# Second attention of a two-layer block: a step function of the scores built from byte patterns and 32-bit exclusive-or

## The diff under test

All four edges now set or clear bits in a byte. Three edges are VectorE thresholds that write 0 or a pattern to a byte plane (`steps8`); the top edge is one sign pass of ScalarE that writes -1, 0 or 1 as a signed byte, masked with its pattern by a bitwise and. The planes are combined by exclusive-or on 32-bit words, four bytes at a time, so such a pass goes over 512 words instead of 2048 elements. The multiply-and-max pass reads the result as unsigned bytes, in units of 0.05. The second sign pass of ScalarE is gone. The tiles `steps8`, `top8`, `flipped` and `mult8` are views of the buffers that were there. The core of the diff:

```diff
-BAND_STEPS = (2.0, 7.0, 2.5)
-BAND_BASE = 6.0
-BAND_UNIT = 0.1
+BAND_FLIPS = (4, 18, 10, 54)
+BAND_FLIP_BASE = 52
+BAND_UNIT = 0.05
...
+        steps8 = band[:, 0:2, :].rearrange("p b t -> p (b t)").bitcast(U8).rearrange("p (k s) -> p k s", k=4)
+        steps32 = band[:, 0:2, :].rearrange("p b t -> p (b t)").bitcast(I32).rearrange("p (k s) -> p k s", k=4)
+        top8 = [sign[:, u, 0, :].bitcast(I8)[:, 0:S] for u in range(2)]
+        top32 = [sign[:, u, 0, :].bitcast(I32)[:, 0:S // 4] for u in range(2)]
...
-            def sign_part(u, edge, a, b):
-                return nc.scalar.activation(sign[:, u, edge, a:b], scores[:, u, a:b], ACT.Sign,
-                                            bias=edge_bias[:, edge:edge + 1], scale=SCALE1)
+            def top_sign(u):
+                return nc.scalar.activation(top8[u], scores[:, u, :], ACT.Sign, bias=edge_bias[:, 1:2], scale=SCALE1)
...
-                    if scores_too:
+                    if scores_too and h == 0:
                         act.wait_ge(s1_ready, j * HALVES + 3 * HALVES)
-                        ins = sign_part(u, h, 0, S)
+                        top_sign(u).then_inc(signs_ready, 1)
...
-            def lower_bands(u, a, b):
-                for k in range(2):
-                    last = nc.vector.tensor_scalar(band[:, k, a:b], scores[:, u, a:b], BAND_EDGES[k] / SCALE1,
-                                                   BAND_STEPS[k], ALU.is_ge, ALU.mult)
+            def lower_steps(u, a, b):
+                for k in range(3):
+                    last = nc.vector.tensor_scalar(steps8[:, k, a:b], scores[:, u, a:b], BAND_EDGES[k] / SCALE1,
+                                                   float(BAND_FLIPS[k]), ALU.is_ge, ALU.mult)
...
-                nc.vector.tensor_tensor(band_sum[:, 0, :], band[:, 0, :], band[:, 1, :], ALU.add)
+                nc.vector.scalar_tensor_tensor(out=flipped[:, 0, :], in0=steps32[:, 0, :], scalar=flip_base,
+                                               in1=steps32[:, 1, :], op0=ALU.bitwise_xor, op1=ALU.bitwise_xor)\
+                  .then_inc(dve_chain, 1)
...
+                dve.wait_ge(dve_chain, at + 2)
+                nc.vector.tensor_tensor(flipped[:, 1, :], flipped[:, 0, :], steps32[:, 2, :], ALU.bitwise_xor)\
+                  .then_inc(dve_chain, 1)
                 if not first:
                     dve.wait_ge(signs_ready, j)
-                nc.vector.tensor_tensor(band[:, 2, :], sign[:, u, 0, :], sign[:, u, 1, :], ALU.add)\
-                  .then_inc(dve_chain, 1)
...
-                nc.vector.tensor_scalar(band_sum[:, 1, :], band[:, 2, :], step, start,
-                                        ALU.mult, ALU.add).then_inc(dve_chain, 1)
+                nc.vector.scalar_tensor_tensor(out=mult32, in0=top32[u], scalar=top_flip, in1=flipped[:, 1, :],
+                                               op0=ALU.bitwise_and, op1=ALU.bitwise_xor).then_inc(dve_chain, 1)
...
-                nc.vector.tensor_tensor(mult[:, :], band_sum[:, 0, :], band_sum[:, 1, :], ALU.add)\
-                  .then_inc(dve_chain, 1)
...
-                nc.vector.tensor_tensor_reduce(out=probs[:, u, :], in0=mult[:, :], in1=s, scale=1.0,
+                nc.vector.tensor_tensor_reduce(out=probs[:, u, :], in0=mult8, in1=s, scale=1.0,
```

More of the change, by code:

```diff
@@ L14 @@
 BF16 = mybir.dt.bfloat16
+U8 = mybir.dt.uint8
+I8 = mybir.dt.int8
+I32 = mybir.dt.int32
 LN_EPS = 1e-5
@@ L171, in build @@
         a3 = sb("a3", [2 * H3, 2, C])
+        top_flip = BAND_FLIPS[3] * 0x01010101
+        flip_base = BAND_FLIP_BASE * 0x01010101
+        steps8 = band[:, 0:2, :].rearrange("p b t -> p (b t)").bitcast(U8).rearrange("p (k s) -> p k s", k=4)
+        steps32 = band[:, 0:2, :].rearrange("p b t -> p (b t)").bitcast(I32).rearrange("p (k s) -> p k s", k=4)
+        top8 = [sign[:, u, 0, :].bitcast(I8)[:, 0:S] for u in range(2)]
+        top32 = [sign[:, u, 0, :].bitcast(I32)[:, 0:S // 4] for u in range(2)]
+        flipped = band_sum[:, 0, :].bitcast(I32).rearrange("p (k s) -> p k s", k=2)
+        mult8 = mult[:, :].bitcast(U8)[:, 0:S]
+        mult32 = mult[:, :].bitcast(I32)[:, 0:S // 4]
         warm = sb("warm", [P, 1])
@@ L694, in attend_act @@
                       .then_inc(p1T_ready, 1)
-                    if scores_too:
+                    if scores_too and h == 0:
                         act.wait_ge(s1_ready, j * HALVES + 3 * HALVES)
-                        ins = sign_part(u, h, 0, S)
+                        top_sign(u).then_inc(signs_ready, 1)
                     for step, n in meanwhile[h]:
                         step(n)
-                if scores_too:
-                    ins.then_inc(signs_ready, 1)
             for h in range(HALVES):
@@ L705, in _ @@
             act.wait_ge(s1_ready, 2 * HALVES)
-            sign_part(1, 0, 0, S)
+            top_sign(1).then_inc(signs_ready, 1)
             fetch_kv(len(KV_JOBS) - 1)
             exponentiate(0, 0)
-            sign_part(1, 1, 0, S).then_inc(signs_ready, 1)
             attend_act(0, 0, exp=False)
@@ L1030, in _, with top_step @@
             BLINKS = 4
-            def lower_bands(u, a, b):
-                for k in range(2):
-                    last = nc.vector.tensor_scalar(band[:, k, a:b], scores[:, u, a:b], BAND_EDGES[k] / SCALE1,
-                                                   BAND_STEPS[k], ALU.is_ge, ALU.mult)
-                return last
[L1041 to L1044, removed]
+            def lower_steps(u, a, b):
+                for k in range(3):
+                    last = nc.vector.tensor_scalar(steps8[:, k, a:b], scores[:, u, a:b], BAND_EDGES[k] / SCALE1,
+                                                   float(BAND_FLIPS[k]), ALU.is_ge, ALU.mult)
+                return last
+            def top_step(u, a, b):
+                nc.vector.tensor_scalar(top8[u][:, a:b], scores[:, u, a:b], BAND_EDGES[3] / SCALE1,
+                                        float(BAND_FLIPS[3]), ALU.is_lt, ALU.mult)
             def bands(j, slot, at, i=None, t=None, g=None):
@@ L1052, in bands @@
                         dve.wait_ge(s1_ready, h + 1)
-                        upper_steps(u, h * HALF, (h + 1) * HALF)
-                        last = lower_bands(u, h * HALF, (h + 1) * HALF)
+                        top_step(u, h * HALF, (h + 1) * HALF)
+                        last = lower_steps(u, h * HALF, (h + 1) * HALF)
                     last.then_inc(dve_chain, 1)
@@ L1057, in bands @@
                     dve.wait_ge(s1_ready, j * HALVES + HALVES)
-                    lower_bands(u, 0, S).then_inc(dve_chain, 1)
+                    lower_steps(u, 0, S).then_inc(dve_chain, 1)
                 if t == 0:
@@ L1068, in bands @@
                     nc.vector.bn_stats(st[:, 3 * T + t, :], attended[:, t, :]).then_inc(bn_done, 1)
+                dve.wait_ge(dve_chain, at + 2)
+                nc.vector.tensor_tensor(flipped[:, 1, :], flipped[:, 0, :], steps32[:, 2, :], ALU.bitwise_xor)\
+                  .then_inc(dve_chain, 1)
                 if not first:
                     dve.wait_ge(signs_ready, j)
-                nc.vector.tensor_tensor(band[:, 2, :], sign[:, u, 0, :], sign[:, u, 1, :], ALU.add)\
-                  .then_inc(dve_chain, 1)
-                dve.wait_ge(dve_chain, at + 2)
+                dve.wait_ge(dve_chain, at + 3)
                 if i is not None:
                     dve.wait_ge(bn_done, i + 1)
-                step, start = (1.0, BAND_BASE - 2 * BAND_STEPS[2]) if first else (BAND_STEPS[2], BAND_BASE)
-                nc.vector.tensor_scalar(band_sum[:, 1, :], band[:, 2, :], step, start,
-                                        ALU.mult, ALU.add).then_inc(dve_chain, 1)
+                nc.vector.scalar_tensor_tensor(out=mult32, in0=top32[u], scalar=top_flip, in1=flipped[:, 1, :],
+                                               op0=ALU.bitwise_and, op1=ALU.bitwise_xor).then_inc(dve_chain, 1)
                 if i is not None:
@@ L1082, in bands @@
                         last.then_inc(stats_ready, 1)
-                dve.wait_ge(dve_chain, at + 3)
-                nc.vector.tensor_tensor(mult[:, :], band_sum[:, 0, :], band_sum[:, 1, :], ALU.add)\
-                  .then_inc(dve_chain, 1)
                 dve.wait_ge(dve_chain, at + 4)
```

## The program it belongs to

```python
def sps_pro(x):
    xn = jax.nn.sigmoid(x)
    mult = jnp.where(xn > 0.95, 2.0, jnp.where(xn > 0.85, 1.5,
           jnp.where(xn < 0.1, 0.1, jnp.where(xn < 0.25, 0.3, 1.0))))
    return x * mult
q, k, v = jnp.split(jnp.einsum('bsd,de->bse', x, W_qkv) + b_qkv, 3, axis=-1)
attn = jnp.einsum('bsd,btd->bst', q, k) * 8 ** -0.5
attn = jax.nn.softmax(sps_pro(attn), axis=-1)
out = jnp.einsum('bst,btd->bsd', attn, v)
```

## The kernel as it stood

| what | value |
|---|---|
| the profiled execution: its own time, which is its span | 394.4 us |
| busy over the span: TensorE, VectorE, ScalarE, GpSimd | 352.6, 309.5, 257.0, 75.0 us |
| busy from 250 to 300 us: TensorE, VectorE, ScalarE | 46.90, 47.66, 49.16 us |
| granted TensorE clock from 250 to 300 us, share of full speed | 1.00 |
| one sign pass of ScalarE (L641) | 2046 ns |
| one multiply-and-max pass of VectorE (L1091) | 2274 ns |
| VectorE's threshold passes of two following tiles start at | 263.38, 272.76 us |
| TensorE's score products of four following tiles start at | 206.67, 215.43, 224.43, 233.85 us |
| the last score products start at (12 tiles after that of 206.67) | 321.63 us |

### One profiled run, no edit

How to read it: one execution, slowest core, us unless ns; L and a number is a source line. 1 busy time by engine, 2 the same in 40 slices (tenths; PEclk the granted TensorE clock), 3 DMA queues, 4 the chain that set the end, 5 groups by cost and what they waited for, 6 DMA issues and landing times.

```text
span 394.4 us, 5761 instructions
## 1 busy us (share of the span) xinstructions
PE 352.6 (89%) x2019; PEld 247.5 (63%) x2019; DVE 309.5 (78%) x638; ACT 257.0 (65%) x338; POOL 75.0 (19%) x108
## 2 busy tenths in 40 slices
PE   1899999999998789979759999999998897999996
PEld 1576877788763113954357776666766666985654
DVE  3849777778752899574989999899989998848763
ACT  1344444353235566565799999999998999554552
POOL 3460010010010000271212222522252215001000
PEclk9989999999999999999969999999999999899999
DMA  6400000000000000000000000000000000000101
GB/s 207 108 3 2 0 2 2 0 0 2 0 2 0 1 0 2 0 1 2 0 0 2 0 0 0 0 0 0 0 0 0 2 0 2 0 2 0 28 27 53
DMA packets 10100, 4.43 MB, mean 11 GB/s; under 512 B 4056, under 2 KB 9952, under 8 KB 10080
## 3 DMA queue, kind: packets, MB, share of 16 engines
q1 hardware_dynamic: 9360, 4.10, 3.8%
q10 hardware_dynamic: 720, 0.07, 0.1%
HBM read 3.12 MB, written 1.05 MB: 11 GB/s over the span
## 4 chain that ended last, share of the span: by engine, by line
PE 47%; issue 24%; DVE 16%; POOL 7%; ACT 3%; DMA 1%; DVEq 0%; POOLq 0%; ACTq 0%
PE b L1291 8%; PE sc L1266 7%; POOL qbuf L444 3%; PE b L1498 3%; PE sc L1539 3%; DVE band L1037 2%; PE turn L1556 2%; POOL rstd L455 2%; PE b L1556 2%; PE turn L1278 2%; PE turn L1239 2%; PE b L1278 2%; DVE band L1071 1%; DVE band L974 1%; DVE mult L1084 1%
## 5 line engine op out<-in xcount | busy, mean ns | idle before, releaser
L1498 PE MATMUL b<-v,pT 128*128 128x128 f32 x512 | 64.4, 280 | 0.0
L1498 PEld LDWEIGHTS b<-v,pT 128*128 128x128 f32 x512 | 61.9, 197 | 0.6 <-issue 0.5
L641 ACT ACTIVATE sign<-scores,edge_bias 128x2048 bf16<-128x2048 f32 x30 | 61.4, 2046 | 0.0
L1480 PE MATMUL sc<-ybuf,qbuf 128*128 128x512 f32 x120 | 54.0, 592 | 0.0
L1489 PE MATMUL turn<-ident,probs 128*128 128x128 f32 x256 | 36.0, 286 | 14.1 <-ACT probs L681 10.5
L1489 PEld LDWEIGHTS turn<-ident,probs 128*128 128x128 f32 x256 | 29.0, 145 | 26.7 <-ACT probs L681 15.3
L692 ACT ACTIVATE pT<-turn 128x1024 f32<-128x1024 f32 x32 | 33.9, 1060 | 7.4 <-PE turn L1489 7.4
L1037 DVE TENSOR_SCALAR band<-scores 128x2048 bf16<-128x2048 f32 (+1 forms) x34 | 37.9, 1158 | 0.0
L1291 PE MATMUL b<-v,pT 128*128 128x128 f32 x272 | 36.3, 280 | 1.0 <-DVE pT L888 0.9
L1091 DVE CUSTOM_DVE_ANT_0 probs<-mult,scores 128x2048 f32<-128x2048 bf16 x16 | 36.4, 2274 | 0.0
L1480 PEld LDWEIGHTS sc<-ybuf,qbuf 128*128 128x128 f32 x120 | 21.8, 190 | 22.5 <-issue 22.5
(11 more groups left out here) (269 smaller groups left out, 636.3 us busy)
## 6 DMA issues: line engine op xcount, KB each, us to landing
xres<-in_L_attn_x SPq DMA_DIRECT2D x4, 256.0 KB, 5.4
out<-xres SPq DMA_DIRECT2D x4, 256.0 KB, 2.3
wmod<-in_L_wmod SPq DMA_DIRECT2D x2, 192.0 KB, 4.3
wmod<-in_L_wmod SPq DMA_DIRECT2D x1, 384.0 KB, 5.5
wfc_raw<-in_L_ffn_w_fc SPq DMA_DIRECT2D x4, 64.0 KB
wpr_raw<-in_L_ffn_w_proj SPq DMA_DIRECT2D x1, 256.0 KB
wqkv<-in_L_attn_W_qkv SPq DMA_DIRECT2D x1, 192.0 KB, 5.4
wqkv_raw<-in_L_attn_Wq SPq DMA_DIRECT2D x1, 64.0 KB, 3.3
```

The source lines that it names most:

```text
L641: return nc.scalar.activation(sign[:, u, edge, a:b], scores[:, u, a:b], ACT.Sign, bias=edge_bias[:, edge:edge + 1], scale=SCALE1)
L1480: last = mm(bank[c], qbuf[:, u, :], kT[:, c * C:(c + 1) * C], start=True, stop=True)
L1498: last = mm(bank[6 + u][:, 0:P], pT[:, k // TPC, k % TPC, :], v[:, k, :], start=(k == 0), stop=(k == T - 1))
```

## Measured

Run time went down by 4.7%.

The kernel with the change took 376.94 us (median of 4 runs, 376.85 to 378.31), the kernel before 394.55 us beside it. The ratio is 0.9533 with a 95% interval of 0.9496 to 0.9571, so about 17.6 us were won, twice the forecast of 8.5 us and outside its range of 383.5 to 390.0 us. Executions of one kernel differ by up to some us: in 25 more of the kernel before, beside the experiments, the times went from 393.56 to 398.12 us.

What follows compares the result with a forecast made beforehand. VectorE (8.3 us a tile) and ScalarE (7.4) would fall below TensorE's 9.0, so TensorE sets the pace; about 6.5 us of waits plus about 2 us at the start give 394.5 - 8.5 = 386.0 us, range 383.5 to 390.0.

Steps and rivals of the forecast that it cites:

- the loop: Score-to-score steps of the second attention: about 6.5 of 7.0 us of TensorE's waits go, twelve steps from 114.96 to 108.0 us.
- the end of the loop: The stretch behind the last tile's score products, up to the next part; the forecast's sum has no term for it.
- the prices: VectorE pass times per tile: 4.35 us removed, a byte threshold pass 1.18 us and three 512-word passes about 2.07 us added.
- the rival that was put aside: Byte output slows VectorE's threshold passes to about 2.27 us: 11.6 us a tile, about 427 us; chance of slower 0.10.
- TensorE's floor: TensorE's tile time in the second attention where it did not wait, taken as 9.00 us (215.43 to 224.43).
- listed waits: TensorE's waits for the exponential ahead of the transposes, 200 to 320 us: 7.0 us, of which about 6.5 would go.
- the start: First tile of the second attention: 2.3 us less serial chain and an earlier ScalarE copy; about 2 us reaches the end.

## Afterwards

### Why the forecast fell short

**The main cause.** The change took 17.6 us off 394.55 because it relieved both engines that had been full, and TensorE then set the pace. With ScalarE's old load put back into the changed kernel it took 390.88 us; with VectorE's old load put back, 393.38 us; with ScalarE relieved alone in the old kernel, 392.25 us, against 376.94 us with both (the kernel before took 395.27 us beside these three). Either relief by itself gives about 1% or less (ratios to the kernel before: 0.9911 with VectorE's, 0.9960 and 0.9914 with ScalarE's), both together 4.7%. In the loop the twelve steps from the fourth tile's score products to the last tile's took 114.96 us before, 111.89 with VectorE relieved alone, 116.33 and 115.18 with ScalarE relieved alone and 105.07 with both.

What failed is the size of the gain, in two terms of the forecast's sum: it put the loop at 6.5 us, from a step of TensorE that was too long, and the end of the loop at nothing. Between the two profiled executions these came to 9.9 and 4.9 us.

**Right: what bounds the loop, and the prices.** The forecast said that VectorE and ScalarE were full at 9.4 us a tile, that VectorE would fall to 8.3 and ScalarE to 7.4 us, and that TensorE would then set the pace. After the change VectorE's row maxima of two following tiles lie 8.28 us apart where it does not wait, ScalarE is busy 7.66 us a step, and TensorE is busy in 105.07 of the 105.07 us of the twelve steps. The three 32-bit passes took 0.67 to 0.69 us each, as the older pass over 512 elements had (0.69). The Trainium skill, in "VectorE: DVE Perf Modes", names the same handle in the section "The TRN2 errata — SBUF-src ops pay a fixed extra latency per instruction" (its copy trick): bf16 data that is copied as 32-bit integers has half the elements and takes half the time. The trace agrees in kind for exclusive-or: 512 words took 0.68 us where 2048 bf16 elements had taken 1.22. These words hold half the bytes of the bf16 elements, though, and no run here reads the same bytes both ways.

**Right: the rival that was put aside.** A byte output could have halved the rate of the threshold passes and made the kernel 33 us slower. It did not: 1237 ns against 1221 with a bf16 output. The Trainium skill, in "VectorE: DVE Perf Modes", section "The perf-mode tier table (the rule you actually need)", gives 1227 ns for a pass of this kind (`tensor_scalar`) over 2048 fp32 elements in SBUF. The trace agrees, with 1237 ns for a byte output.

**Wrong: the size of TensorE's floor.** The forecast took TensorE's step without a wait as 9.00 us, from the second to the third of the four score starts that the table before lists (215.43 to 224.43). The step ahead of it in the same table (206.67 to 215.43) took 8.76 us, and that was the floor: 8.756 us in all twelve steps after. The step of 9.00 us still held a wait that no view lists, since the booked end of the matmuls covers it: its transposes began 0.13 us after ScalarE had ended the exponential, and 3.62 us behind the start of the scores, where after the change, without a wait, they began 3.44 us behind it. That the transposes waited there is read from these times; the rest of the 0.24 us is not followed up. The same 675 matmuls were booked as 107.98 us busy before and 105.07 after, both at a granted clock of 1.00, which is TensorE's 2.4 GHz. So 7.0 us of listed waits stood for 9.9 us in the loop, 2.9 more; the forecast had counted 6.5.

**Wrong: the end of the loop was left out.** The forecast counted nothing behind the last score products and gave no reason. There the profiled execution after is 4.9 us shorter. Before, the engines ahead of TensorE came late to the last tiles: TensorE waited 1.76 us for the normalised rows and 0.78 us for an exponential, and for the next 4.35 us its granted clock was 0.61, most of it at the lower level of 1.2 GHz, where the same work took 2.71 us after, at 1.00. Of the 4.9 us, 0.7 are the last step, 2.6 the stretch with the waits and 1.6 the clock. Both reliefs were needed for the waits too: the listed waits of this stretch came to 2.54 us before, to 2.49 with ScalarE's old load put back, to 2.62 with VectorE's put back, to 2.30 with ScalarE relieved alone in the old kernel, and to 0.18 with both relieved. The 1.6 us of the clock are not shown to be owed to the change: the low clock followed before and with ScalarE's load put back, and with the other two kernels, behind waits of nearly the same length, the same work took 2.71 and 2.72 us at 1.00. The page of before shows the spot: in the clock line of its 40 slices the 35th has an 8.

**Nearly right: the start.** Forecast were 2 us from a shorter first tile on VectorE and a copy of ScalarE that no longer stands behind a sign pass; measured were 3.0. TensorE waited 1.65 us instead of 3.54 for the copy and 1.42 us instead of 2.45 for the first exponential. The two come apart when only one engine is relieved: with ScalarE's sign pass put back the waits were 3.54 and 1.42 us, with ScalarE relieved alone in the old kernel 1.64 and 2.45.

The sum of what was measured: 9.9 us in the loop, 3.0 at its start and 4.9 at its end make 17.8 us between the two profiled executions, against 17.6 between the medians. About 16 us of it are waits that the change took away; 1.6 are the low clock at the end, whose cause stays open. What was not tried is a lighter VectorE still; since no wait of TensorE is left in the twelve steps, the trace leaves little there to win.

### What to carry to other kernels

When two engines are full at the same pace and a third is close behind, a change that relieves one of them can show almost nothing (about 1% here), and one that relieves both shows everything down to the third engine's floor (4.7% here); judge the reliefs together. Take that floor from the shortest step in which the third engine ran its whole sequence, not from its busy time or its listed waits, which left 2.9 of 9.9 us out here. Where a pipelined loop drains into the next part, an engine that comes late can cost its lag once more (2.6 us here), and in some executions a stretch of low clock behind the wait: look at the drain by itself.

### What the runs showed of the hardware

- A threshold pass from fp32 that writes bytes ran as fast as one that writes bf16 (1237 and 1221 ns over 2048 elements), and two-input bitwise passes over 512 words of 32 bits took 674 to 692 ns, with and without a scalar operation ahead of the second input.
- Behind some waits of TensorE came a stretch of about 4.4 us with a mean granted clock of about 0.6: 4.42 us at 0.59 after the waits of 2.45 and 3.54 us at the start before, 4.36 us at 0.61 after those of 1.42 and 1.65 us at the start after, and 4.35 us at 0.61 after the waits of 1.76 and 0.78 us at the end of the loop before.
- The length of the wait alone did not decide it. In the kernel with ScalarE relieved alone, two waits had 2.33 us each: the transposes and products behind the first (at 264.99) took 2.74 us at a granted clock of 1.00, those behind the second (at 304.90) 4.36 us at 0.61. At the end of the loop waits of 1.84 and 0.78 us, in the kernel with VectorE's load put back, had no low clock behind them.
